# Routed experts written out over four buffers with separate semaphores, and a layout with four neighbouring model dimensions per partition

## The chip, the cores and the metric

The kernel runs on one core of one Trainium2 chip. The metric is the device time of one execution in microseconds (us); three runs are shown as their median. A profiled execution has its own time beside them, with a span that goes from its first to its last instruction. The core has a matrix engine (TensorE, PE), a vector engine (VectorE, DVE), a scalar engine (ScalarE, ACT), a general engine (GpSimd, POOL) and a queue engine (SyncE, SP). Weight loads of the matrix engine are shown apart as PEld.

## The reference

The program computes one transformer layer over 4096 tokens of 512 model dimensions in fp32. The modulation vectors come from a conditioning vector: `mod = silu(c) @ wmod` gives six vectors of 512, a shift and a scale and a gate for each half of the layer. The first half is `x + ga * attention(layernorm(x) * (1 + ca) + sa)`, with 16 query heads of 32 and one shared key and value head, rotary positions and a full softmax. The second half is `x + gb * ffn(layernorm(x) * (1 + cb) + sb)`. Its core, cut to what matters:

```python
scores = softmax(x @ gate_w.T)                    # 16 experts
topk_w, topk_i = top_k(scores, 4)                 # four experts for a token, weights normalised
# each expert takes its first 256 tokens in token order; xg: (16, 256, 512)
gact = silu(einsum('ech,ehi->eci', xg, w_gate))   # 512 -> 352
mid  = gact * einsum('ech,ehi->eci', xg, w_up)
eout = einsum('eci,eih->ech', mid, w_down) * wbuf[..., None]
y = zeros.at[token of the slot].add(eout)
shared = silu(x @ sw_gate) * (x @ sw_up) @ sw_down   # 512 -> 704 -> 512, all tokens
return y + shared
```

## The kernel before

The kernel has five stages, each a block of code of its own for every engine, with a meeting of all engines between them. `project_phase` computes the modulation vectors, normalises the tokens, and projects them to queries, keys and values. `attention_phase` takes 128 units of one head by 512 queries; its loop over blocks of 16 units runs the middle six blocks, and the first and the last block are written out (lines 496 to 505). `route_phase` normalises the tokens again, transposes and modulates them, scores the 16 experts and finds each token's slots. `shared_phase` runs the shared expert and writes each token's normalised row, its number and its 16 weights into `xg`, 256 slots for an expert. `expert_phase` runs the 16 routed experts and adds their results to the output.

Model dimensions are laid over partitions in four chunks: chunk k holds dimensions 128k to 128k+127, one in each partition. The tokens get there by transposes in TensorE (line 275 for the attention, line 961 for the routing, line 1379 for the expert's rows), where the data is the stationary operand, loaded into the array, and the identity matrix is streamed. The weights get there in the transfers, which read them as `(k p) n -> p k n`. The modulation vectors come from line 258, one matmul for each 128 by 128 piece of `wmod`, with the piece as the stationary operand and a single column streamed; lines 940 and 1352 apply them as a scale and a bias per partition. The gate weights of the routing are transposed in line 950.

The expert stage is pipelined over two buffers for each of the row, weight and result tiles. SP issues five transfers for an expert (lines 1297 to 1301): its rows, gate weights, up weights, and the down weights in two pieces. All five count on one semaphore for that buffer. The loads of the first two experts are issued at once. The load of expert e+2 waits for expert e's scaled results and for its row numbers (lines 1309 and 1310).

TensorE's order for expert e is: the hidden matmuls of e (three groups of 128, 128 and 96 columns, gate and up, line 1390), the eight transposes of the rows of e+1 (line 1379, behind the wait of line 1376 for all five transfers of e+1), then the down matmuls of e (line 1401), which need the product of the last group. ScalarE computes the sigmoid of each group (line 1362) and then the modulated columns of e+1 (line 1352). VectorE multiplies (lines 1430 and 1432) and scales the down results by slot weight and gate (line 1438). GpSimd copies the token numbers out of the rows of e+1 (line 1319) after the additions of e-1 have landed, and issues the two indirect transfers that add expert e's results to the output (line 1331). The loop of every engine runs over pairs of experts; its waits compare with register values.

Of the kernel before, what the change touches and what calls it, by code (L numbers as in the profile page):

```python
# [121 lines left out]
def project_phase(nc, sem, kept, x, c, wmod, w_attn, rope, q_parts, k_ext, v_ext):  # L122


    with ExitStack() as ctx:
# [724 lines left out]
def route_phase(nc, sem, kept, gate_w, x2, h_all, n_all, slot_of, weight_of, sw_gate, sw_up, w_in, w_loaded):  # L850


    with ExitStack() as ctx:  # L853
# [45 lines left out]
        def _(sp):  # L899

            def load_shared():
                for w, at in ((sw_gate, 0), (sw_up, FT * P)):
                    sp.dma_start(w_in[:, :, at:at + FT * P], w.rearrange("(k p) n -> p k n", p=P)[:, :, 0:FT * P]).then_inc(w_loaded, 16)
                for w, at in ((sw_gate, 2 * FT * P), (sw_up, 2 * FT * P + FR)):
                    sp.dma_start(w_in[:, :, at:at + FR], w.rearrange("(k p) n -> p k n", p=P)[:, :, FT * P:FS]).then_inc(w_loaded, 16)

# [40 lines left out]
        def _(pe):  # L947
            pe.wait_ge(gate_loaded, 16)
            for k in range(KC):
                last = pe.transpose(ps_g[:, k, :], gate_rows[:, k * P:(k + 1) * P], kept.ident[0:NE, 0:NE])  # L950
# [3 lines left out]
            def turn_tiles(b, tiles):  # L954
                for j in tiles:
# [4 lines left out]
                    for k in range(KC):  # L960
                        last = pe.transpose(ps_t[j % 2][:, k * P:(k + 1) * P], xn[j % 2][:, k * P:(k + 1) * P], kept.ident[:, :])
# [290 lines left out]
def expert_phase(nc, sem, kept, w_gate, w_up, w_down, xg, out):  # L1252
# [3 lines left out]
    FR = FI - (FT - 1) * P  # L1256
    with ExitStack() as ctx:
# [3 lines left out]
        wg = [sb(f"wg{n}", [P, KC, FI]) for n in range(2)]  # L1261
        wu = [sb(f"wu{n}", [P, KC, FI]) for n in range(2)]
        wd = [sb(f"wd{n}", [P, FT, D]) for n in range(2)]
        rows = [sb(f"slot_rows{n}", [P, NSLOT, XW]) for n in range(2)]
# [14 lines left out]
        loaded, added = [sem(f"expert_loaded{n}") for n in range(2)], sem("eout_added")  # L1279
# [3 lines left out]
        LOADS = 5  # L1283
# [5 lines left out]
        def one(ap, e):  # L1289
            return ap[bass.ds(e, 1)].rearrange("a p k n -> p (a k) n")  # L1290
# [4 lines left out]
        def _(sp):  # L1295
            def load(e, n):
                sp.dma_start(rows[n][:, :, :], one(rows_of, e)).then_inc(loaded[n], 16)  # L1297
                sp.dma_start(wg[n][:, :, :], one(wg_of, e)).then_inc(loaded[n], 16)  # L1298
                sp.dma_start(wu[n][:, :, :], one(wu_of, e)).then_inc(loaded[n], 16)  # L1299
                sp.dma_start(wd[n][:, 0:FT - 1, :], one(wd_of, e)).then_inc(loaded[n], 16)  # L1300
                sp.dma_start(wd[n][0:FR, FT - 1, :], w_down[bass.ds(e, 1), (FT - 1) * P:FI, :].rearrange("a p n -> (a p) n")).then_inc(loaded[n], 16)  # L1301
# [12 lines left out]
        def _(pool):  # L1314
            def stage(e, n, loads):

                pool.wait_ge(loaded[n], 16 * LOADS * loads)
                number = rows[n][:, :, D].bitcast(I32)
                pool.tensor_tensor(add_to[n][:, :], number, nothing[:, :], ALU.add).then_inc(to_ready, 1)  # L1319

            def add(e, n, loads, first=False):

                pool.wait_ge(to_ready, e + 1)
                pool.wait_ge(e_ready, NSLOT * (e + 1) + 1)

                if not first:
                    pool.wait_ge(added, 16 * NSLOT * e)
                if loads is not None:
                    stage(e + 1, 1 - n, loads)
                for s in range(NSLOT):  # L1330
                    pool.indirect_dma_start(out=out, out_offset=bass.IndirectOffsetOnAxis(ap=add_to[n][:, s:s + 1], axis=0),  # L1331
                                            in_=e_out[n][:, s, :], in_offset=None, compute_op=ALU.add).then_inc(added, 16)
# [3 lines left out]
            stage(0, 0, 1)  # L1336
            add(0, 0, 1, first=True)
            add(1, 1, 2)
            with pool.Fori(1, NE // 2 - 1) as i:
                for n in range(2):  # L1340
                    add(2 * i + n, n, i + 1 + n)
            add(NE - 2, 0, NE // 2)
            add(NE - 1, 1, None)
# [3 lines left out]
        def _(act):  # L1347
            def modulate(e, n):

                act.wait_ge(turned, e + 1)  # L1350
                for k in range(KC):
                    last = act.activation(cols[n][:, k, :], ps_x[:, k, :], ACT.Identity,  # L1352
# [3 lines left out]
            def hidden(e, n):  # L1356
# [7 lines left out]
            modulate(0, 0)  # L1364
            with act.Fori(0, NE // 2 - 1) as i:
                for n in range(2):
                    hidden(2 * i + n, n)
                    modulate(2 * i + n + 1, 1 - n)
# [138 lines left out]
```

## Time and profile before

| | |
|---|---|
| median of three runs | 4821.15 us (4818.14 to 4821.82) |
| profiled execution, its own time | 4813.21 us |
| span of the profiled execution | 4811.5 us |
| mean granted clock of TensorE | 0.971 of full speed |
| busy share of the span | PE 94%, PEld 56%, DVE 66%, ACT 50%, POOL 70% |
| moved by transfers | 224.74 MB, mean 47 GB/s |
| expert stage | from 4440.4 us to the end of the span |

Times inside the profile are microseconds from the start of the span. A granted clock of 1.00 is the upper of TensorE's two levels, 2.4 GHz, and 0.50 the lower, 1.2 GHz; a value between is a mean over a stretch that has both. The ends of matmuls are modelled, so neighbouring ones overlap a little. Each fp32 matmul leaves two records. The largest groups of the page are those of the attention stage: additions of probabilities in GpSimd (2755.0 us), maxima in VectorE (2509.4 us), exponentials in ScalarE (2066.6 us), and three groups of matmuls (1707.4, 1649.3 and 990.2 us).

### The profile page before, as it was taken

To read this page: it belongs to the slowest core of one execution; us is meant where nothing else is said; L and a number is where in the kernel's file an instruction comes from. 1 tells how busy PE (TensorE), PEld (TensorE's weight loads), DVE (VectorE), ACT (ScalarE), POOL (GpSimd) and SP (SyncE) were. 2 spreads that over 40 slices of the span, in tenths; PEclk is the share of its full clock that TensorE was granted. 3 is DMA by queue.
4 is the path that set the end of the run, shared out by engine and by line. 5 is a ranking of instruction groups with operands and counts; after the bars stand their busy time and mean duration, and the time that the engine had idled before them with its cause. 6 is when DMAs were issued, how large, how long until landed. Compare 5 with 4: busy or idle time off the path is not lost. (4 is left out here: it accounts for less than half of the span.)

```text
span 4811.5 us, 79875 instructions
## 1 busy us (share of the span) xinstructions
PE 4537.0 (94%) x23064; PEld 2716.6 (56%) x23064; DVE 3174.6 (66%) x5606; ACT 2399.4 (50%) x4818; POOL 3344.1 (70%) x1734
## 2 busy tenths in 40 slices
PE   6889999999999999999999999999999759998887
PEld 4546666666666566666666665666666224333655
DVE  4468887787788778878887887888788352221111
ACT  1326666666566666666665665666566420000111
POOL 1339998898899889888988998899889338200111
PEclk9979999999999999999999999999999889999988
DMA  4221110100010010001100100100010231111444
GB/s 154 87 72 43 39 45 24 38 22 24 21 37 23 20 37 23 22 21 37 25 20 19 41 23 20 37 23 23 21 37 19 77 112 46 35 35 60 144 144 116
DMA packets 206438, 224.74 MB, mean 47 GB/s; under 512 B 100221, under 2 KB 116605, under 8 KB 205504
## 3 DMA queue, kind: packets, MB, share of 16 engines
q1 hardware_dynamic: 189584, 195.10, 13.8%
q0 software_dynamic: 14848, 17.12, 1.6%
q10 hardware_dynamic: 1584, 7.47, 0.4%
q8 instruction: 194, 3.18, 0.3%
q14 instruction: 228, 1.87, 0.1%
HBM read 124.31 MB, written 86.07 MB: 44 GB/s over the span
## 5 line engine op out<-in xcount | busy, mean ns | idle before, releaser
L586 POOL TENSOR_TENSOR pool_sum<-pool_sum,probs 128x1024 f32<-128x1024 f32 x1152 | 2755.0, 2391 | 243.7 <-ACT probs L634 151.3
L739 DVE TENSOR_REDUCE chunk_max<-ps_max 128x1 f32<-128x512 f32 x4096 | 2509.4, 682 | 576.7 <-PE ps_max L648 575.7
L634 ACT ACTIVATE probs<-ps_s 128x512 f32<-128x512 f32 x4096 | 2066.6, 624 | 605.7 <-PE ps_s L655 605.5
L655 PE MATMUL ps_s<-q_ext,k_ext 98*128 98x512 f32 x4096 | 1707.4, 417 | 17.3 <-issue 15.9
L648 PE MATMUL ps_max<-k_ext,q_ext 96*128 96x512 f32 x4096 | 1649.3, 405 | 14.5 <-DVE chunk_max L739 9.7
L648 PEld LDWEIGHTS ps_max<-k_ext,q_ext 96*128 96x128 f32 x4096 | 1267.8, 310 | 168.6 <-DVE chunk_max L739 28.0
L655 PEld LDWEIGHTS ps_s<-q_ext,k_ext 98*128 98x128 f32 x4096 | 777.9, 190 | 473.1 <-issue 450.9
L663 PE MATMUL ps_acc<-probs,v_ext 128*32 128x512 f32 x8192 | 990.2, 601 | 1.0 <-ACT probs L634 1.0
L663 PEld LDWEIGHTS ps_acc<-probs,v_ext 128*32 128x32 f32 x8192 | 214.4, 109 | 441.0 <-issue 439.7
L586 POOL TENSOR_TENSOR pool_sum<-probs 128x1024 f32<-128x1024 f32 x128 | 304.0, 2375 | 178.8 <-ACT probs L634 178.6
L676 PE MATMUL ps_s<-probs,v_ext 128*32 128x512 f32 x2560 | 351.3, 592 | 0.0
L611 ACT ACTIVATE sum_copy<-ps_s 128x512 f32<-128x512 f32 x128 | 76.5, 597 | 496.9 <-PE ps_s L676 469.5
L1191 ACT ACTIVATE sig<-ps_g 128x512 f32<-128x512 f32 (+1 forms) x48 | 28.6, 596 | 432.8 <-PE ps_g L1207 432.8
L676 PEld LDWEIGHTS ps_s<-probs,v_ext 128*32 128x32 f32 x2560 | 96.4, 110 | 229.8 <-issue 229.5
L1334 POOL MEMSET nothing<- 128x2 int32 x1 | 0.1, 100 | 320.1 <-POOLq L1099 320.1
L1319 POOL TENSOR_TENSOR add_to<-slot_rows,nothing 128x2 int32<-128x2 int32 x16 | 3.0, 186 | 286.1 <-DVE e_out L1438 275.6
L1217 PE MATMUL ps_d<-sw_dn,mid 128*128 128x512 f32 (+1 forms) x384 | 184.6, 628 | 17.7 <-DVE mid L1241 17.7
L1207 PE MATMUL ps_g<-h_all,sw_in 128*128 x384 | 175.2, 599 | 18.1 <-PEq L853 18.1
L203 POOL TENSOR_TENSOR early<-by_cos,by_sin 128x256 f32<-128x256 f32 x64 | 46.9, 733 | 200.7 <-DVE by_sin L380 200.7
L292 PE MATMUL ps_qkv<-w_attn_sb,h_t 128*128 128x64 f32 (+1 forms) x512 | 152.7, 442 | 24.9 <-ACT h_t L223 24.9
L603 ACT ACTIVATE acc_copy<-ps_acc 128x512 f32<-128x512 f32 x128 | 76.5, 598 | 189.3 <-PE ps_acc L663 179.2
L757 DVE TENSOR_REDUCE weighed<-acc_parts 128x256 f32<-128x1024 f32 x64 | 126.9, 2024 | 41.3 <-DMA acc_parts<-acc_copy 41.3
(173 smaller groups left out, 2539.6 us busy)
## 6 DMA issues: line engine op xcount, KB each, us to landing
acc_parts<-acc_copy SPq DMA_DIRECT2D x512, 64.0 KB, 2.0
q_ext<-q_part SPq DMA_DIRECT2D x384, 64.0 KB, 1.8
q_part<-early SPq DMA_DIRECT2D x16, 1024.0 KB, 5.6
wg<-in_L_ffn_w_gate_dram SPq DMA_DIRECT2D x16, 704.0 KB, 5.2
wu<-in_L_ffn_w_up_dram SPq DMA_DIRECT2D x16, 704.0 KB, 9.7
x_row<-x SPq DMA_DIRECT2D x34, 256.0 KB, 2.7
xg<-blank SPq DMA_DIRECT2D x16, 529.0 KB, 3.1
slot_rows<-xg SPq DMA_DIRECT2D x16, 529.0 KB, 3.8
```

The costliest lines, as they stand in the source:

```text
L292: last = pe.matmul(ps_qkv[n][:, lo:hi], h_t[n][:, k, :], w_sb[:, k, lo:hi], start=(k == 0), stop=(k == KC - 1))
L586: pool.tensor_tensor(pool_sum[n][:, :], before[:, :], probs[i][:, :], ALU.add).then_inc(pool_step, 1)
L603: act.activation(acc_copy[n][:, :], ps_acc[:, :], ACT.Copy).then_inc(acc_copied, 1)
L634: act.activation(probs[j][:, m * BLK:(m + 1) * BLK], ps_s[:, place_of(kt, first), :], ACT.Exp, scale=SCALE).then_inc(exp_done, 1)
L648: pe.matmul(ps_max[:, i % 4, :], q_ext[n][0:QROWS, :].rearrange("r (p j) -> r p j", j=TPB)[:, :, j], k_ext[0:QROWS, part * BLK:(part + 1) ...
L655: pe.matmul(ps_s[:, place_of(kt, first), :], k_ext[:, kt * P:(kt + 1) * P], q_ext[v][:, :], start=True, stop=True).then_inc(s_done, 1)
L663: last = pe.matmul(ps_acc[HD * c:HD * (c + 1), :], v_ext[:, kt, 0:HD], probs[kt // 2][:, (kt % 2) * BLK:(kt % 2 + 1) * BLK], start=(g == 0 ...
L676: last = pe.matmul(ps_s[HD * c:HD * (c + 1), place, :], v_ext[:, 0, HD:2 * HD], moving, start=(i < 4), stop=(i >= len(halves) - 4))
L739: ve.tensor_reduce(chunk_max[n][:, i // CHUNKS, i % CHUNKS:i % CHUNKS + 1], ps_max[:, i % 4, :], AX.X, ALU.max).then_inc(max_done, 1)
L757: ve.tensor_reduce(weighed[:, at], acc_parts[:, :, at].rearrange("p c n -> p n c"), AX.X, ALU.add).then_inc(acc_merged, 1)
L1207: last = pe.matmul(bank[:, :], w_in[:, k, at:at + P], h_all[:, k, bass.ds(b * BLK, BLK)], start=(k == 0), stop=(k == KC - 1))
L1217: last = pe.matmul(ps_d[j % 2][:, :], mid[0:M, f, j * P:(j + 1) * P], w_dn[0:M, f, :], start=(f == 0), stop=(f == FT))
```

## The change

The expert stage is written out: the loops over pairs are gone, every expert has its own instructions, with constant waits. Row tiles and weight tiles get four buffers instead of two; columns, hidden products, results and row numbers keep two. The one semaphore of a buffer becomes three: one for the rows, one for gate and up weights, one for the down weights. The transposes and the row numbers wait for the rows alone, the hidden matmuls wait for the gate and up weights, the down matmuls for the down weights. SP issues the loads of the first four experts at once and that of expert e after the results of e-4. VectorE's scaling of expert e gets a wait of its own for the additions of expert e-2.

The layout of the second half of the layer changes: partition p holds the model dimensions 4p to 4p+3, and chunk k holds the dimensions 4p+k. The transfers read the gate and up weights of the routed experts and of the shared expert as `(p k) n -> p k n`, so that the four rows of a partition are neighbours in memory. The transposes of lines 950, 961 and 1379 take every fourth element of a row, and so does line 258 for the second half's two modulation vectors (chunks 3 and 4). Down weights, gates, `xg` and the attention stay as they are.

```diff
-                        last = pe.matmul(ps_col[:, col:col + 1], wmod_sb[:, k, chunk * D + f * P:chunk * D + (f + 1) * P],
+                        at = slice(chunk * D + f, (chunk + 1) * D, KC) if chunk > 2 else slice(chunk * D + f * P, chunk * D + (f + 1) * P)
+                        last = pe.matmul(ps_col[:, col:col + 1], wmod_sb[:, k, at],
                                          silu_c[:, k:k + 1], start=(k == 0), stop=(k == KC - 1))
...
-                    sp.dma_start(w_in[:, :, at:at + FT * P], w.rearrange("(k p) n -> p k n", p=P)[:, :, 0:FT * P]).then_inc(w_loaded, 16)
+                    sp.dma_start(w_in[:, :, at:at + FT * P], w.rearrange("(p k) n -> p k n", p=P)[:, :, 0:FT * P]).then_inc(w_loaded, 16)
...
-                last = pe.transpose(ps_g[:, k, :], gate_rows[:, k * P:(k + 1) * P], kept.ident[0:NE, 0:NE])
+                last = pe.transpose(ps_g[:, k, :], gate_rows[:, k::KC], kept.ident[0:NE, 0:NE])
...
-                        last = pe.transpose(ps_t[j % 2][:, k * P:(k + 1) * P], xn[j % 2][:, k * P:(k + 1) * P], kept.ident[:, :])
+                        last = pe.transpose(ps_t[j % 2][:, k * P:(k + 1) * P], xn[j % 2][:, k::KC], kept.ident[:, :])
...
+    DEEP = 4
...
-        loaded, added = [sem(f"expert_loaded{n}") for n in range(2)], sem("eout_added")
+        rows_loaded, in_loaded, down_loaded = ([sem(f"{w}_loaded{n}") for n in range(DEEP)] for w in ("erows", "ein", "edown"))
+        added = sem("eout_added")
...
-        wg_of, wu_of = (w.rearrange("e (k p) n -> e p k n", p=P) for w in (w_gate, w_up))
+        wg_of, wu_of = (w.rearrange("e (p k) n -> e p k n", p=P) for w in (w_gate, w_up))
...
-            for n in range(2):
-                load(n, n)
-            with sp.Fori(0, NE // 2 - 1) as i:
-                for n in range(2):
-                    e = 2 * i + n
-
-                    sp.wait_ge(e_ready, NSLOT * (e + 1) + 1)
-                    sp.wait_ge(to_ready, e + 1)
-                    load(e + 2, n)
+            for e in range(NE):
+                n = e % DEEP
+                if e >= DEEP:
+
+                    sp.wait_ge(e_ready, NSLOT * (e - DEEP + 1) + 1)
+                    sp.wait_ge(to_ready, e - DEEP + 1)
+                sp.dma_start(rows[n][:, :, :], rows_of[e]).then_inc(rows_loaded[n], 16)
+                sp.dma_start(wg[n][:, :, :], wg_of[e]).then_inc(in_loaded[n], 16)
+                sp.dma_start(wu[n][:, :, :], wu_of[e]).then_inc(in_loaded[n], 16)
+                sp.dma_start(wd[n][:, 0:FT - 1, :], wd_of[e]).then_inc(down_loaded[n], 16)
+                sp.dma_start(wd[n][0:FR, FT - 1, :], w_down[e, (FT - 1) * P:FI, :]).then_inc(down_loaded[n], 16)
...
-            def turn(e, n, loads):
-                pe.wait_ge(loaded[n], 16 * LOADS * loads)
+            def turn(e):
+                pe.wait_ge(rows_loaded[e % DEEP], 16 * (e // DEEP + 1))
                 for s in range(NSLOT):
                     for k in range(KC):
-                        last = pe.transpose(ps_x[:, k, s * P:(s + 1) * P], rows[n][:, s, k * P:(k + 1) * P], kept.ident[:, :])
+                        last = pe.transpose(ps_x[:, k, s * P:(s + 1) * P], rows[e % DEEP][:, s, k:D:KC], kept.ident[:, :])
                 last.then_inc(turned, 1)
...
+            def hidden(e):
                 pe.wait_ge(cols_ready, e + 1)
+                pe.wait_ge(in_loaded[e % DEEP], 32 * (e // DEEP + 1))
...
+            def down(e):
+                pe.wait_ge(down_loaded[e % DEEP], 32 * (e // DEEP + 1))
                 pe.wait_ge(mid_ready, (e + 1) * FT + 1)
...
+            turn(0)
+            for e in range(NE):
+                hidden(e)
+                if e + 1 < NE:
+                    turn(e + 1)
+                down(e)
...
+                    if e >= 2:
+                        ve.wait_ge(added, 16 * NSLOT * (e - 1))
+                    ve.scalar_tensor_tensor(out=e_out[e % 2][:, s, :], in0=ps_d[s][:, :], scalar=rows[e % DEEP][:, s, D + 1 + e:D + 2 + e],
+                                            in1=kept.gb[:, :], op0=ALU.mult, op1=ALU.mult).then_inc(e_ready, 1)
```

## Rows read from the trace of the kernel before

**Rows 1.** The chain of waits around one expert: start us, us, what.

```profile
4609.49 10.39 DMA wd<-in_L_ffn_w_down_dram
4619.92 1.97 PE ps_x L1379 x8
4621.89 6.95 PE ps_ed L1401 x12
```

**Rows 2.** What TensorE waited for, whole span: us in total, times, longest us.

```profile
PE ps_x L1379 <- DMA wd<-in_L_ffn_w_down_dram: 67.9, 15, 17.6
...
PE ps_s L655 <- issue: 15.9, 5, 3.5
```

**Rows 3.** Stretches: length, busy us (count) by engine, clock, DMA share, GB/s.

```profile
4606.20:4629.00 22.80, 19.26 (x70) 13.25 (x69) 4.04 (x9) 3.08 (x7) 3.29 (x3) 0.85 0.48 142
4629.00:4650.50 21.50, 18.21 (x70) 12.81 (x69) 4.02 (x9) 3.08 (x7) 3.29 (x3) 0.92 0.52 150
4739.50:4759.60 20.10, 16.60 (x70) 11.70 (x69) 4.03 (x9) 3.08 (x7) 3.29 (x3) 1.00 0.55 161
4130.00:4430.00 300.00, 288.96 (x643) 119.95 (x642) 65.71 (x95) 21.82 (x32) 0.00 (x0) 0.98 0.09 31
```

**Rows 4.** The timeline at the start of expert 0: start us, us, engine, line, operation.

```profile
4450.96 1.97 PE L1379 MATMUL ps_x<-ident,slot_rows 128*128 128x128 f32 x8 [17.62 <-DMA wd<-in_L_ffn_w_down_dram]
...
4455.03 3.48 PE L1390 MATMUL ps_gu<-slot_cols,wg 128*128 128x256 f32 x8 [2.11 <-ACT slot_cols L1352]
```

**Rows 5.** The timeline of TensorE from expert 0's last hidden matmuls to expert 1.

```profile
4465.26 1.89 PE L1390 MATMUL ps_gu<-slot_cols,wu 128*96 128x256 f32 x8
4466.99 1.04 PE L1379 MATMUL ps_x<-ident,slot_rows 128*128 128x128 f32 x8
4468.60 5.42 PE L1401 MATMUL ps_ed<-wd,emid 128*128 128x512 f32 x12 [0.58 <-DVE emid L1432]
4473.86 0.38 PE L1390 MATMUL ps_gu<-slot_cols,wg 128*128 128x256 f32 x1
```

**Rows 6.** The timeline of TensorE in expert 15, the last.

```profile
4782.52 1.89 PE L1390 MATMUL ps_gu<-slot_cols,wg 128*128 128x256 f32 x8
...
4794.42 5.42 PE L1401 MATMUL ps_ed<-wd,emid 128*128 128x512 f32 x12 [1.38 <-DVE emid L1432]
```

**Rows 7.** Expert 0's loads: SP's issues, and size and us to landing.

```profile
4440.38 0.38 SPq L1297 DMA_DIRECT2D slot_rows<-xg  x1
...
4441.32 0.50 SPq L1299 DMA_DIRECT2D wu<-in_L_ffn_w_up_dram  x1
...
wu<-in_L_ffn_w_up_dram SPq DMA_DIRECT2D x1, 704.0 KB, 6.9
slot_rows<-xg SPq DMA_DIRECT2D x1, 529.0 KB, 4.0
```

**Rows 8.** The additions to the output, line 1331, whole span.

```profile
DMA to landing us min/median/max: 4.7/7.9/8.9
```

**Rows 9.** VectorE by line: duration ns min/median/max, first and last start, forms.

```profile
L106 DVE TENSOR_TENSOR inv<-stats x2: 214/214/215, 46.5 to 3804.6; 128x32 f32<-128x32 f32 x2
...
L116 DVE TENSOR_TENSOR inv<-inv x2: 192/192/193, 48.7 to 3807.0; 128x32 f32<-128x32 f32 x2
...
L757 DVE TENSOR_REDUCE weighed<-acc_parts x64: 1874/2031/2061, 436.4 to 3775.3; 128x256 f32<-128x1024 f32 x64
```

**Rows 10.** Weight loads: two shapes by busy us and mean ns; routing; modulation.

```profile
L1390 PEld LDWEIGHTS ps_gu<-slot_cols,wg 128*128 128x128 f32 x8 | 1.5, 189 | 0.6 <-issue 0.5
...
L1390 PEld LDWEIGHTS ps_gu<-slot_cols,wu 128*96 128x96 f32 x8 | 1.3, 163 | 0.4
...
L961 PEld LDWEIGHTS ps_x2t<-ident,x2n x128: 137/142/231, 3810.4 to 3869.6; 128*128 128x128 f32 x128
...
24.52 27.38 PEld L258 LDWEIGHTS ps_col<-silu_c,early 128*128 128x128 f32 x128 [24.52 <-DMA early<-in_L_wmod_dram]
```

**Rows 11.** One pass of the routing's loop, a stretch as in rows 3.

```profile
3825.80:3833.20 7.40, 5.72 (x28) 2.82 (x28) 4.73 (x10) 5.70 (x16) 0.00 (x0) 1.00 0.41 138
```

More of the change, by code:

```diff
@@ L1259, in sb @@
             return ctx.enter_context(nc.sbuf_tensor(name, shape, dt))
[L1261 to L1264, printed above, removed]
+        wg = [sb(f"wg{n}", [P, KC, FI]) for n in range(DEEP)]
+        wu = [sb(f"wu{n}", [P, KC, FI]) for n in range(DEEP)]
+        wd = [sb(f"wd{n}", [P, FT, D]) for n in range(DEEP)]
+        rows = [sb(f"slot_rows{n}", [P, NSLOT, XW]) for n in range(DEEP)]
         cols = [sb(f"slot_cols{n}", [P, KC, CAP]) for n in range(2)]
@@ L1295, in _ @@
         def _(sp):
[L1296 to L1301, printed above, removed]
@@ L1313, in _, with stage @@
         @block.gpsimd
         def _(pool):
[L1315 to L1321, printed above, removed]
+            def stage(e):
+                pool.wait_ge(rows_loaded[e % DEEP], 16 * (e // DEEP + 1))
+                number = rows[e % DEEP][:, :, D].bitcast(I32)
+                pool.tensor_tensor(add_to[e % 2][:, :], number, nothing[:, :], ALU.add).then_inc(to_ready, 1)
@@ L1323, in add @@
+            pool.memset(nothing[:, :], 0).then_inc(nothing_ready, 1)
+            pool.wait_ge(nothing_ready, 1)
+            stage(0)
+            for e in range(NE):
                 pool.wait_ge(to_ready, e + 1)
                 pool.wait_ge(e_ready, NSLOT * (e + 1) + 1)
-                if not first:
+                if e:
                     pool.wait_ge(added, 16 * NSLOT * e)
-                if loads is not None:
-                    stage(e + 1, 1 - n, loads)
+                if e + 1 < NE:
+                    stage(e + 1)
@@ L1330, in add @@
                 for s in range(NSLOT):
-                    pool.indirect_dma_start(out=out, out_offset=bass.IndirectOffsetOnAxis(ap=add_to[n][:, s:s + 1], axis=0),
-                                            in_=e_out[n][:, s, :], in_offset=None, compute_op=ALU.add).then_inc(added, 16)
-            pool.memset(nothing[:, :], 0).then_inc(nothing_ready, 1)
-            pool.wait_ge(nothing_ready, 1)
[L1336 to L1341, printed above, removed]
@@ L1342, in _ @@
-            add(NE - 2, 0, NE // 2)
-            add(NE - 1, 1, None)
+                    pool.indirect_dma_start(out=out, out_offset=bass.IndirectOffsetOnAxis(ap=add_to[e % 2][:, s:s + 1], axis=0),
+                                            in_=e_out[e % 2][:, s, :], in_offset=None, compute_op=ALU.add).then_inc(added, 16)
             pool.wait_ge(added, 16 * NSLOT * NE)
@@ L1347, in _, with modulate @@
         def _(act):
-            def modulate(e, n):
+            def modulate(e):
                 act.wait_ge(turned, e + 1)
                 for k in range(KC):
-                    last = act.activation(cols[n][:, k, :], ps_x[:, k, :], ACT.Identity,
+                    last = act.activation(cols[e % 2][:, k, :], ps_x[:, k, :], ACT.Identity,
                                           bias=kept.mod_cols[:, 2, k:k + 1], scale=kept.mod_cols[:, 3, k:k + 1])
                 last.then_inc(cols_ready, 1)
-            def hidden(e, n):
+            def hidden(e):
                 for f in range(FT):
@@ L1387, in hidden @@
                     pe.wait_ge(mid_ready, e * FT + (f if f >= 2 else 1))
-                    for half, w in enumerate((wg[n], wu[n])):
+                    for half, w in enumerate((wg[e % DEEP], wu[e % DEEP])):
                         for k in range(KC):
-                            last = pe.matmul(ps_gu[f % 2][0:M, half, :], w[:, k, f * P:f * P + M], cols[n][:, k, :],
+                            last = pe.matmul(ps_gu[f % 2][0:M, half, :], w[:, k, f * P:f * P + M], cols[e % 2][:, k, :],
                                              start=(k == 0), stop=(k == KC - 1))
                     last.then_inc(gu_done, 1)
-            def down(e, n):
+            def down(e):
+                pe.wait_ge(down_loaded[e % DEEP], 32 * (e // DEEP + 1))
                 pe.wait_ge(mid_ready, (e + 1) * FT + 1)
@@ L1400, in down @@
                         M = P if f < FT - 1 else FR
-                        last = pe.matmul(ps_d[s][:, :], mid[n][0:M, f, s * P:(s + 1) * P], wd[n][0:M, f, :],
+                        last = pe.matmul(ps_d[s][:, :], mid[e % 2][0:M, f, s * P:(s + 1) * P], wd[e % DEEP][0:M, f, :],
                                          start=(f == 0), stop=(f == FT - 1))
                     last.then_inc(d_done, 1)
-            turn(0, 0, 1)
-            with pe.Fori(0, NE // 2 - 1) as i:
-                for n in range(2):
-                    hidden(2 * i + n, n)
-                    turn(2 * i + n + 1, 1 - n, i + 1 + n)
-                    down(2 * i + n, n)
-            hidden(NE - 2, 0)
-            turn(NE - 1, 1, NE // 2)
-            down(NE - 2, 0)
-            hidden(NE - 1, 1)
-            down(NE - 1, 1)
+            turn(0)
+            for e in range(NE):
+                hidden(e)
+                if e + 1 < NE:
+                    turn(e + 1)
+                down(e)
         @block.vector
```

45 lines of the change are left out of this document (17 added, 28 removed).

## The prediction

> **What bounds the kernel now.** I read the page first: TensorE is busy in 94% of the span, so the attention, which no edit touches, stays as it is. What the change can move is the last 371 us, the experts, and I went there by the chain of waits, the list of what TensorE waited for, a table of stretches and the timeline of single experts.
>
> The chain repeats one pattern for each expert [rows 1]: a transfer that lands 10.4 us after the last of its five issues, eight transposes (L1379) and twelve down matmuls (L1401); the scaling of their result (L1438) releases the next load. The reader is to see that nothing else is in it: with two buffers, the load of expert e+2 is issued only when expert e is finished, and one semaphore counts all five transfers, so TensorE may not even transpose the rows until the last piece of the down weights is in. That wait is TensorE's largest in this stage: 67.9 us in 15 pieces, 17.6 of them at the start [rows 2]. The first gate and up matmuls of expert 0 begin at 4455.03, those of expert 15 at 4782.52 [rows 4, 6]: 327.49 us for 15 experts, 21.8 each.
>
> The wait costs twice. A stretch of one expert shows 22.8 us at a granted clock of 0.85, with 19.26 us of TensorE busy; another, where the clock was at 1.00 throughout, has the same work in 16.60 us and takes 20.1 [rows 3]. So about 3.5 us of an expert are idle and the other two or so are matmuls at the lower of the two clock levels, 1.2 GHz, behind that idle time.
>
> **The change part by part.**
>
> *Four buffers.* Load e waits for expert e-4, so it is issued about three periods, over 50 us, before its use. Expert 0's load, issued from 4440.38 on, let TensorE go at 4450.96, 10.6 us later [rows 4, 7]. The transfer engines hold: a share of 0.48 in 22.8 us [rows 3] is 11 us of all sixteen engines per expert, under the 17 us that follow. The transfer leaves the path, and TensorE is late next.
>
> *The period without the wait.* Expert 0 had its data, and expert 15 waits for no next one, so they show it. From the start of expert 15's hidden matmuls to the start of its down matmuls: 4794.42 - 4782.52 = 11.90 us, of which 1.38 is a gap in which TensorE waits for the sigmoid and two multiplications [rows 6]. In expert 0 the next expert's transposes stood in that gap: the hidden matmuls end at 4467.15, the down matmuls start at 4468.60, a gap of 1.45 us although 1.04 us of transposes is in it [rows 5]. I add the 0.07. Down matmuls to the next hidden ones: 4473.86 - 4468.60 = 5.26 us. Sum 17.23 us. The first period keeps its slow start: 4473.86 - 4455.03 = 18.83. So 15 periods are 18.83 + 14 x 17.23 = 260.1 us instead of 327.5: **-67.4 us**.
>
> *A semaphore for each kind of data.* The rows of expert 0 land 4.0 us after their issue at 4440.38, at 4444.4; its up weights 6.9 us after 4441.32, at 4448.2 [rows 7]. The transposes start at 4444.4 instead of 4450.96; from them to the first hidden matmul it is 4.07 us [rows 4]: 4448.5, just after the weights. **-6.5 us.** The loads of experts 2 and 3 queue behind and take nothing from it; they are needed 30 us later.
>
> *Written out.* Register arithmetic and branches go. The new code is read in a straight line. TensorE's only waits for nothing visible in the attention are 15.9 us in 5 pieces of up to 3.5 us [rows 2], at the ends of passes of the block loop; the first and the last block, written out with the same instructions, are not among them. I count 0 for the experts; the upper bound is one such piece per expert, a rival below.
>
> *Added waits.* On VectorE the scaling now waits for the additions of the expert before the last; behind it are that engine's next multiplications, and TensorE after them. An addition lands in at most 8.9 us [rows 8] and has two periods, 34 us, less some 4 us for GpSimd's two issues: 0. It was implied before by the row numbers' wait. If additions took longer than a period, each us more would cost 14. TensorE's waits for input and down weights pass at once when the loads are ahead: 0. SP has nothing behind its wait but later loads.
>
> *Four neighbouring dimensions per partition.* The gate and up weights then come in runs four times as long; hidden by TensorE in any case, 0, and I give it nothing at the start either. The price is that TensorE loads transposed data and part of the modulation weights with a step of 16 bytes between columns: 64 loads in L258, 4 in L950, 128 in L961, 128 in L1379. No row of before shows TensorE reading so. Bounds: from below 0, as the columns are the same and the array may set the pace. From above the nearest rows, VectorE's: an addition over 32 elements takes 214 ns with a step of 24 bytes and 192 without, 0.7 ns an element more, and a reduction over elements 2 KB apart takes 2031 ns for 1024 [rows 9], so some 1.8 ns an element, 0.23 us for 128 columns. On TensorE an ordinary load takes 189 ns for 128 columns and 163 for 96, 0.81 ns a column and some 85 ns fixed; a transpose's load takes 142, so 0.45 ns a column, and the transposes follow each other every 0.11 us [rows 5, 10]. The value nearest to both is that strided transpose loads fall to the pace of ordinary ones, 0.05 us more each, and the ordinary ones of L258 stay. Then an expert's eight cost 0.4 us, in a gap with 0.57 idle: 0. In the routing all 128 are 6.4 us. Of a pass of its loop, 7.4 us, TensorE is busy for 5.7 [rows 11], so about three quarters of them lie on the path: **+5 us**.
>
> The Trainium skill speaks against this edit: "Advanced Engine Details and Errata", section "SBUF Cachelines", says that an access which reaches a new 16-byte line each time pays a penalty, and that two hits per line are wanted. VectorE's rows agree with it; for TensorE no row here shows it. With the full pace of VectorE for it the sum would be that of the first rival, without any penalty 5 us less than mine.
>
> Sum: -67.4 - 6.5 + 5 = **-69 us**. The profiled execution took 4813.2 us (span 4811.5, 1.7 around it) and would take 4744. It is 7.9 us under the median of the runs, 4821.15; the saving is in one stage, so I take it from the median: **4752 us**.
>
> **The rivals.**
>
> *Strided loads cost what VectorE's reads cost:* one every 0.23 us instead of 0.11. An expert's eight then take 1.04 + 8 x 0.12 = 2.0 us, 0.4 more than the 1.04 + 0.57 that are free: 14 x 0.4 = 5.6. The routing, three quarters of 128 x 0.12: 11.5. L258: its 128 loads take 27.38 us [rows 10], 0.21 each, and 64 of them 0.02 more: 1. Together 18, so 4747 + 18 = 4765 us; with 85 ns fixed on top of each, 4781. For it: VectorE. Against it: a rate of one column in 0.8 ns that TensorE asks for on ordinary loads is half of what it takes in transposes, so there is some room.
>
> *The clock does not come back.* The wait goes, but the matmuls keep the mean speed they have now, 18.7 us busy per expert (19.26 and 18.21 in neighbours) instead of 16.6: 14 x 2.1 = 30, so 4782 us. For it: experts at 0.85 and 0.92. Against: 0.98 in the 300 us of the shared expert, with TensorE as busy, and 1.00 in the routing, with gaps as small [rows 3, 11].
>
> *Straight code is fetched late.* One such piece, 15.9 / 5 = 3.2 us, per expert: 15 x 3.2 = 48, so 4800 us. Against it, the written-out blocks of the attention.
>
> *Slower.* The strided loads alone would have to eat the whole gain. On the path are 64 of L258, about 96 of the routing, and 8 x 14 of the experts less 0.57 us of gap each: 272x - 8 > 74 from x = 0.30 us on, a load of 0.41 us or 3.2 ns a column. At 0.45 us (x = 0.34) it would be 272 x 0.34 - 8 - 74 = +10, 4831 us. Against it: 1.8 ns is the worst that any row shows.
>
> *It does not do what it says:* if load e+4 waited for something later than expert e, the old period would return. SP's only waits are the scaling of e-4 and its row numbers; I give this no chance of its own.
>
> **How the numbers follow.** Forecast 0.55, strided loads 0.25, clock 0.09, fetch 0.05, slower 0.03, a mixture that leaves no difference 0.03. The forecast's own range, 4740 to 4760, has strided loads that cost nothing (-5), the 4 us by which the runs of before differ, and the 5 us that a clock of 0.98 would cost in the experts (4% of 260 us at half speed, so 2% lost). To hold 8 in 10 the range goes on to the strided loads' upper end and the clock: 4740 to 4783. A measurement of this kernel can tell about 0.2%, 10 us, from no change: faster 0.94, same 0.03, slower 0.03.
>
> **What would show it.** Right: TensorE's wait for the down weights before L1379 is gone, hidden matmuls of neighbouring experts start 17.2 us apart at a clock near 1.00, the first at about 4448 (if the earlier stages end where they did), and the weight loads of the four strided lines go from 0.14 to about 0.19 us (ordinary ones in L258 stay). Wrong: loads of 0.23 us and more there, a routing loop over 8.2 us, idle put down to issue within the experts, or periods set by GpSimd's additions.

## The result, and the profile after

The changed kernel takes 4745.55 us (median of four runs, 4742.82 to 4746.4). The kernel before, run beside it, took 4821.48 us (4818.14 to 4822.96). The ratio is 0.9842 with a 95% interval from 0.9826 to 0.9858: 76 us less, where 4752 us had been forecast. The profiled execution after took 4746.4 us, with a span of 4744.7 and a mean granted clock of 0.977.

The chain that ended last, by line, on the page of the changed kernel:

```profile
PE 6%; issue 0%; DMA 0%; POOL 0%; ACT 0%; DVE 0%; POOLq 0%
PE ps_gu L1372 4%; PE ps_ed L1384 2%; PE ps_x L1360 0%; DMA slot_rows<-xg 0%; POOL out_dram L1326 0%; ACT slot_cols L1336 0%; DVE e_out L1416 0%; POOLq L1322 0%
```

The reader is to see what is missing. The transfer that stood in the chain once for each expert [rows 1] is down to one load of rows at the start, and the chain now runs through the hidden matmuls (line 1390 of before is now 1372), the down matmuls (1401 is now 1384) and the transposes (1379 is now 1360).

What TensorE waited for in the expert stage after (line, releaser, us in total, times, longest):

```profile
PE ps_x L1360 <- DMA slot_rows<-xg: 11.0, 1, 11.0
PE ps_ed L1384 <- issue: 8.5, 16, 1.4
```

The 67.9 us for the down weights [rows 2] are gone. What is left per expert is the half microsecond before the down matmuls. Stretches of two neighbouring experts and of most of the stage (length, busy us and count by engine, clock, DMA share, GB/s):

```profile
4612.70:4629.88 17.18, 16.71 (x69) 11.99 (x69) 4.04 (x8) 3.08 (x7) 3.29 (x3) 1.00 0.64 189
4629.88:4647.06 17.18, 16.71 (x69) 12.00 (x69) 4.04 (x8) 3.08 (x7) 3.29 (x3) 1.00 0.63 188
4480.00:4720.00 240.00, 233.40 (x951) 167.46 (x951) 56.05 (x112) 43.13 (x98) 45.66 (x43) 1.00 0.57 165
```

Where an expert took 20.1 to 22.8 us at a clock of 0.85 to 1.00 [rows 3], each takes 17.18 now, and the clock is at its upper level from 4480 to 4720 us. The timeline of TensorE in expert 0 (start us, us, engine, line, operation, idle time before it):

```profile
4456.20 3.59 PE L1372 MATMUL ps_gu<-slot_cols,wg 128*128 128x256 f32 x8 [2.02 <-ACT slot_cols L1336]
...
4468.26 1.12 PE L1360 MATMUL ps_x<-ident,slot_rows 128*128 128x128 f32 x8
4469.85 5.39 PE L1384 MATMUL ps_ed<-wd,emid 128*128 128x512 f32 x12 [0.47 <-issue]
```

The first hidden matmuls begin 8.0 us after the stage's first instruction (4448.2) instead of 14.6 after it (4440.4), and those of expert 15 at 4715.62. So the two profiled executions compare like this: start of the stage -6.6 us; fifteen periods 327.49 to 4715.62 - 4456.20 = 259.42, which is -68.1; the last expert +0.1; the stages ahead of it +7.8, of which 6.3 in the routing (121.6 to 127.9) and 1.4 up to the projection's first matmul (69.8 to 71.2). The sum is -66.8, the difference of the spans. The medians differ by 76 because the profiled execution of before was one of its shorter ones, 8.3 us under the median. Over all sets the kernel before took from 4808.07 to 4830.51 us, at mean granted clocks of 0.972 down to 0.968, and the changed kernel from 4742.82 to 4752.49, at 0.976 to 0.978: the change took away most of the spread too. Where the longer runs of before lose their time is not shown, as only one of them has a trace.

### The profile page after: what moved, and what is told of

Read it like the earlier page. It is cut to its first block and busy times, and to the rows that moved or that the text cites. A ratio compares the mean times of both kernels' runs of the same rounds, so it can differ in the third digit from the quotient of the medians.

```text
span 4744.7 us, 79438 instructions
## 1 busy us (share of the span) xinstructions
PE 4521.3 (95%) x23064; PEld 2709.0 (57%) x23064; DVE 3173.3 (67%) x5606; ACT 2399.2 (51%) x4818; POOL 3345.3 (71%) x1734
## 3 DMA queue, kind: packets, MB, share of 16 engines
q1 hardware_dynamic: 177296, 195.10, 13.8%
```

## The experiments

Two edits could each have removed the wait, more buffers or separate semaphores, and the forecast had credited the buffers with nearly all of it. So the main question was which one does it. The second was whether the lost clock comes from idle time as such; the third what the layout and the writing out are worth. The table has all runs; the stage is the expert stage of the profiled execution, 371.1 us before and 296.5 after.

| run | what it is | median (lowest to highest) | ratio to before [95%] | stage |
|---|---|---|---|---|
| one_semaphore | changed kernel, one semaphore a buffer | 4753.49 (4752.31 to 4755.14) | 0.9859 [0.9844, 0.9874] | 302.1 |
| two_buffers | changed kernel, two buffers | 4749.01 (4748.4 to 4751.83) | 0.9852 [0.9837, 0.9867] | 296.1 |
| loop_split | kernel before, three semaphores | 4746.48 (4742.95 to 4750.87) | 0.9843 [0.9829, 0.9856] | 299.2 |
| after_again | changed kernel | 4749.86 (4746.43 to 4752.49) | 0.9850 [0.9837, 0.9864] | 296.5 |
| idle_kept | changed kernel, idle time put back | 4817.36 (4809.45 to 4821.43) | 0.9986 [0.9976, 0.9995] | 367.2 |
| old_layout | changed kernel, old layout | 4750.16 (4747.6 to 4751.05) | 0.9853 [0.9838, 0.9868] | 297.8 |
| layout_only | kernel before, new layout | 4814.66 (4806.49 to 4823.24) | 0.9987 [0.9978, 0.9996] | 357.6 |
| written_out | kernel before, written out | 4814.0 (4805.11 to 4828.63) | 0.9987 [0.9977, 0.9997] | 368.8 |
| down_early | changed kernel, finer wait for products | 4737.24 (4736.42 to 4738.65) | 0.9824 [0.9811, 0.9837] | 285.6 |
| loop_split_early | kernel before, three semaphores, finer wait | 4731.66 (4730.09 to 4742.77) | 0.9817 [0.9804, 0.9831] | 284.6 |

The changed kernel itself came out at 4745.55 and at 4749.86 in two sets, so 4 us between sets mean nothing.

**One semaphore, four buffers.** The four buffers stay; all five loads count on one semaphore again, and the waits for input and down weights go.

```diff
-        rows_loaded, in_loaded, down_loaded = ([sem(f"{w}_loaded{n}") for n in range(DEEP)] for w in ("erows", "ein", "edown"))
+        loaded = [sem(f"expert_loaded{n}") for n in range(DEEP)]
...
-                pe.wait_ge(rows_loaded[e % DEEP], 16 * (e // DEEP + 1))
+                pe.wait_ge(loaded[e % DEEP], 80 * (e // DEEP + 1))
...
-                pe.wait_ge(in_loaded[e % DEEP], 32 * (e // DEEP + 1))
-                pe.wait_ge(down_loaded[e % DEEP], 32 * (e // DEEP + 1))
```

> The changed kernel with four buffers but one semaphore for all five loads of a buffer, as before; TensorE's transposes and the row numbers wait for all of them. If four buffers alone take the wait away, every load but the first is complete long before it is wanted: the experts stay 17.2 us apart, and only the first start is later, by 6.5 us: 4752 us. If it was the separate semaphores that took it away, the experts go back to about 21 us: about 4810 us.

Its TensorE waits in the expert stage:

```profile
PE ps_x L1360 <- DMA wd<-in_L_ffn_w_down_dram: 16.9, 1, 16.9
PE ps_ed L1382 <- DVE emid L1406: 7.8, 16, 1.4
```

The wait for the down weights is there once, for expert 0, and for no other expert. Four buffers alone remove the periodic wait; what is lost against the changed kernel is the start, where the first hidden matmuls begin 13.8 us into the stage instead of 8.0.

**Two buffers, three semaphores.**

```diff
-    DEEP = 4
+    DEEP = 2
```

> The changed kernel with two buffers instead of four; the three semaphores, the written-out code and the layout stay. Theory of the prediction: the load was issued too late, and four buffers take it off the path. With two it is issued after expert e for e+2 again; if that alone makes the wait, the experts are about 21 us apart and the time is about 4812 us (only the earlier start of 6.5 us is left). Rival: with separate semaphores two buffers are enough. Counted from the start of expert e+1's hidden matmuls, the load of e+2 is issued after 1.3 us; rows land 4 us later, gate and up weights about 8 to 10 us later, the last down weights about 13 us later, at 5, 11 and 14 us; they are needed at 10.4, 17.2 and 29 us. Then no wait is left, the experts stay 17.2 us apart, and the time is 4746 us, that of the changed kernel.

A stretch over most of the stage (columns as above):

```profile
4480.00:4720.00 240.00, 233.40 (x952) 167.45 (x951) 56.57 (x112) 43.16 (x98) 45.63 (x43) 1.00 0.63 189
```

It is the row of the changed kernel once more, 233.40 us of TensorE in 240 at full clock. The third and fourth buffer are worth nothing that these runs can tell. In the steady state separate semaphores alone do what four buffers alone do.

**Three semaphores in the kernel before.** Everything else stays: loops, two buffers, old layout.

```diff
-                pe.wait_ge(loaded[n], 16 * LOADS * loads)
+                pe.wait_ge(rows_loaded[n], 16 * loads)
...
-            def hidden(e, n):
+            def hidden(e, n, loads):
                 pe.wait_ge(cols_ready, e + 1)
+                pe.wait_ge(in_loaded[n], 32 * loads)
...
-            def down(e, n):
+            def down(e, n, loads):
+                pe.wait_ge(down_loaded[n], 32 * loads)
```

> The kernel before with one edit only: the semaphore of a buffer becomes three (rows, gate and up weights, down weights), and TensorE waits for each where it uses it. Loops over pairs, two buffers and the old layout stay. If the separate semaphores are enough and writing out is worth nothing, the experts are 17.2 us apart and the time is that of two buffers and of the old layout in the runs so far: 4749 to 4751 us. If the code in a straight line had a part in it, the returns of the loop show: 3.2 us for each of 7 returns would be 22 us more, 4772 us. If two buffers were enough only with the longer runs of the new layout, part of the wait comes back: with down weights landing 13 us after the start of the load there is still room, so I give that little.

The whole gain, with a few lines: -77 us. The reason is in the times at which each piece is used. First SP's issues of one expert's load in this kernel, then TensorE from the transposes of that expert's rows to its first hidden matmuls (timeline), then the loads with their size and median us from issue to landing:

```profile
4598.15 0.38 SPq L1297 DMA_DIRECT2D slot_rows<-xg  x1
...
4599.18 0.46 SPq L1299 DMA_DIRECT2D wu<-in_L_ffn_w_up_dram  x1
...
4600.61 0.39 SPq L1301 DMA_DIRECT2D wd<-in_L_ffn_w_down_dram  x1
```

```profile
4607.27 1.04 PE L1379 MATMUL ps_x<-ident,slot_rows 128*128 128x128 f32 x8
4608.89 5.42 PE L1403 MATMUL ps_ed<-wd,emid 128*128 128x512 f32 x12 [0.58 <-DVE emid L1434]
4614.14 1.89 PE L1391 MATMUL ps_gu<-slot_cols,wg 128*128 128x256 f32 x8
```

```profile
wu<-in_L_ffn_w_up_dram SPq DMA_DIRECT2D x16, 704.0 KB, 9.9
slot_rows<-xg SPq DMA_DIRECT2D x16, 529.0 KB, 3.8
...
wd<-in_L_ffn_w_down_dram SPq DMA_DIRECT2D x16, 192.0 KB, 10.3
```

The rows are wanted at 4607.27, 9.1 us after their issue, and take 3.8. The up weights are wanted 15.0 us after their issue, and take 9.9. The last piece of the down weights lands at about 4610.9; it is wanted only by that expert's down matmuls, some 12 us behind its first hidden ones, but the old wait asked for it at 4607.27: that is 3.6 us of idle time in every expert, the 3.5 of before.

The Trainium skill has the rule behind this ("DMA: Bandwidth & Descriptors", section "Rules for kernel authors"): issue the transfer early, compute, and wait on its semaphore late. The trace agrees: here only the waits were moved, not one issue, for 77 us.

**Idle time put back.** VectorE writes four scratch tiles after an expert's last product, and TensorE waits for these before the next transposes. Nothing waits for a transfer that did not before.

```diff
+                if e:
+                    pe.wait_ge(idle_over, e)
...
+                if e + 1 < NE:
+                    for j in range(4):
+                        last = ve.memset(pad[:, j, :], 0.0)
+                    last.then_inc(idle_over, 1)
```

> The changed kernel with an idle time put back that has no transfer in it: after the last product of each expert VectorE writes four scratch tiles (0.48 us each), and TensorE waits for them before the next transposes, so it stands idle for some 3.4 us as in the kernel before. If the idle time itself brings the clock down, the experts show a granted clock of 0.85 to 0.92 and are 21 to 22 us apart, as before: about 4811 us. If the slower matmuls of before came from the transfers beside them, the clock stays near 1.00 and an expert is 10.4 + 3.4 + 1.1 + 5.4 = 20.3 us: 4746 + 15 x 3.1 = 4792 us.

TensorE's wait, two neighbouring stretches of one expert each, and the down matmuls in each of the two (timeline), all of this kernel:

```profile
PE ps_x L1364 <- DVE pad L1416: 54.5, 15, 3.6
```

```profile
4550.00:4571.74 21.74, 18.11 (x73) 12.41 (x72) 5.98 (x12) 3.08 (x7) 3.29 (x3) 1.00 0.49 149
4571.74:4594.57 22.83, 19.20 (x70) 13.20 (x68) 5.98 (x12) 3.08 (x7) 3.29 (x3) 0.85 0.47 142
```

```profile
4566.58 5.32 PE L1388 MATMUL ps_ed<-wd,emid 128*128 128x512 f32 x12
...
4587.64 7.09 PE L1388 MATMUL ps_ed<-wd,emid 128*128 128x512 f32 x12
```

Idle time of 3.6 us before every expert's transposes, with the data long there, brings back the kernel before: 4817.36 us, a clock of 0.85 in one expert and 1.00 in the next, the same twelve matmuls in 7.09 us and in 5.32. The stage grew by 70.7 us. Of these, 47 are idle time (54.5, less the 8.5 - 1.4 = 7.1 us of small gaps that it covers), and the other 23 are slower matmuls. The wait did cost twice, and the second price is that of idle time, not of a transfer.

**Old layout in the changed kernel.** All six places of the layout go back, as in

```diff
-        wg_of, wu_of = (w.rearrange("e (p k) n -> e p k n", p=P) for w in (w_gate, w_up))
+        wg_of, wu_of = (w.rearrange("e (k p) n -> e p k n", p=P) for w in (w_gate, w_up))
...
-                        last = pe.transpose(ps_x[:, k, s * P:(s + 1) * P], rows[e % DEEP][:, s, k:D:KC], kept.ident[:, :])
+                        last = pe.transpose(ps_x[:, k, s * P:(s + 1) * P], rows[e % DEEP][:, s, k * P:(k + 1) * P], kept.ident[:, :])
```

> The changed kernel with the old layout (one dimension of each chunk per partition, no strided reads, weight rows of 1408 bytes in the transfers). If strided weight loads cost 0.05 us each in the routing, as predicted, it is 5 us faster than the changed kernel: 4741 us. The trace of the changed kernel shows loads of 0.210 us instead of 0.142, but a routing pass only 0.19 us longer, and 1.1 us more in the modulation: by that 2 to 3 us faster, 4743 us. If the longer runs make up for it, equal or slower, 4746 to 4750 us. By the first rival of the prediction, strided loads at VectorE's pace, 18 us faster: 4728 us.

By the price of the strided loads alone it would have been 2 to 5 us faster. It is 0.3 us above the changed kernel's second set and 4.6 above the first, so the medians show no price of the new layout. In the experts the period is 17.18 us with either layout. Over all profiled executions the routing took 121.6 to 125.7 us with the old layout (five, mean 123.2) and 124.4 to 129.7 with the new (seven, mean 126.6). The price of the layout there is about 3 us by these means.

**The layout alone in the kernel before** (the same six places the other way).

> The kernel before with the layout alone (four neighbouring dimensions per partition); loops, two buffers and one semaphore stay. The load ends on the path here, so longer runs could show a gain: gate and up weights are 1408 of the 2641 KB of a load that takes 10.6 to 13 us. If runs of 5632 bytes move faster than runs of 1408, by a fifth say, the load is 1.2 us shorter and 15 experts give 18 us back: 4805 us. If not, only the strided loads are left: 2 to 5 us slower, 4824 to 4827 us; at VectorE's pace 18 slower, 4840 us.

The loads of the up weights in the kernel before, and in this one (us from issue to landing):

```profile
DMA to landing us min/median/max: 6.9/9.7/11.8
```

```profile
DMA to landing us min/median/max: 6.5/7.5/10.7
```

The longer runs show in the up weights, but little of that reaches TensorE, which waits here for the last piece of the down weights: its median goes from 10.4 to 10.1 us, and that of the gate weights from 5.2 to 5.1. TensorE's wait for the down weights goes from 67.9 to 60.8 us, and the profiled stage is 13.5 us shorter. The medians differ by 7 us (0.13%), with runs spread over 17 us, so neither the size nor the cause of a gain is settled.

**Written out alone**: the code of the change with `DEEP = 2`, one semaphore and the old layout.

```diff
-    DEEP = 4
+    DEEP = 2
...
-                pe.wait_ge(rows_loaded[e % DEEP], 16 * (e // DEEP + 1))
+                pe.wait_ge(loaded[e % DEEP], 80 * (e // DEEP + 1))
```

> The kernel before with the writing out alone: every expert has its own code and constant waits, with two buffers, one semaphore and the old layout. If the loop cost nothing, the wait for the last piece of the down weights stands where it stood and the experts stay 21 to 22 us apart: 4821 to 4824 us, as before. If the registers and branches were a part of it, 16 experts show it: 0.5 us each would be 8 us less.

TensorE still waits for the down weights, 66.1 us in 15 pieces, and the profiled stage is 2.3 us shorter. The median is 6 us below that of before in a set where before itself ran from 4808.07 to 4829.51: what writing out is worth, if anything, stays open.

**A finer wait for the products.** The down matmuls wait for each group's product, not for all three ahead of the first.

```diff
-                pe.wait_ge(mid_ready, (e + 1) * FT + 1)
...
+                        if s == 0:
+                            pe.wait_ge(mid_ready, e * FT + f + 2)
```

> The changed kernel with one more edit: the down matmuls of an expert wait for each of the three groups of products where they use it, not for all three at their start, so the first four records run while the last group is still in ScalarE and VectorE. In the trace of the changed kernel TensorE is idle for 0.47 us before each expert's down matmuls and for 1.43 us in the last expert: 15 x 0.47 + 1.4 = 8.4 us less, 4737 us. If something else is late at once (the scaled results of the expert before, or the columns of the next), less than half of it: 4742 us or more.

The timeline of TensorE between two experts of this kernel:

```profile
4602.25 1.12 PE L1360 MATMUL ps_x<-ident,slot_rows 128*128 128x128 f32 x8
4603.20 5.32 PE L1385 MATMUL ps_ed<-wd,emid 128*128 128x512 f32 x12
4608.36 1.89 PE L1372 MATMUL ps_gu<-slot_cols,wg 128*128 128x256 f32 x8
...
4618.72 1.11 PE L1360 MATMUL ps_x<-ident,slot_rows 128*128 128x128 f32 x8
```

The gap of 0.47 us is gone, and the period is 4618.72 - 4602.25 = 16.47 us instead of 17.18. That is 0.71 us, more than the idle time alone: the down matmuls start 0.95 us behind the transposes' start instead of 1.59, so the two groups, whose ends are modelled, now overlap by 0.17. This is the next 11 us of the stage, where 8.4 had been expected, and TensorE has no idle time left between these experts.

**The best of the runs: three semaphores and the finer wait in the kernel before**, that is the edits of the third and the last experiment, with loops, two buffers and the old layout.

> The kernel before with two edits: three semaphores for a buffer instead of one, and the down matmuls wait for each group of products where they use it. Loops, two buffers and the old layout stay. In the changed kernel the second edit took 8 to 12 us, and the gap that it closes is the same here: 4738 us, as fast as the changed kernel with it. If two buffers are too few for the shorter period of 16.7 us (the load of e+2 is needed 1 us sooner for an expert, its up weights 15 us after the issue instead of 16, and land after about 11), a wait for the weights shows in TensorE's list: each us of it would be 14 us.

```profile
4500.00:4700.00 200.00, 200.00 (x829) 143.23 (x828) 49.32 (x98) 39.13 (x89) 39.42 (x36) 1.00 0.68 198
```

In this stretch TensorE is busy all the time at full clock, with loops and two buffers. At 4731.66 us it is the fastest median of all, 14 and 18 us below the changed kernel's two; from down_early, 5.6 us above it in another set and inside its spread, it is not told apart. No wait for weights shows. The period is 16.39 us against the 16.47 of down_early: the transposes take 1.04 us with the old layout and 1.12 with the new, and once TensorE has no gap to hide them in, these 0.08 us an expert are paid.

## Why the prediction was right, and where it was not

**The bound and the period: right.** 259.42 us for fifteen periods stand against the forecast's 260.1, 17.18 against 17.23 for one, 18.88 against 18.83 for the first. The period was put together from the two experts of before that had no wait, and these were good witnesses. Both terms of the wait's price came back, the idle time and the clock. The forecast's last step was less good: it took the saving off the median, as if the 7.9 us by which the median of before lay above its profile would stay. They did not, and so the median came out 6.5 us under the 4752 while the profiled execution, 4746.4, came out 2 us over its 4744.

**"Four buffers": the gain is real, its cause was named too narrowly.** This step gave the -67.4 us to the buffers, because load e+4 is issued three periods ahead. one_semaphore shows that this is enough, but two_buffers and loop_split show that it isn't needed. The old wait came from two things together: a load issued only after expert e, and a semaphore that made the first user of expert e+2 wait for the last piece. The step read the chain's transfer, 10.4 us from the last issue [rows 1], as a transfer too late for the kernel, when it was too late only for the transposes. Rows 7 had the clue: rows in 4.0 us, up weights in 6.9.

**"A semaphore for each kind": right at the start, too small as a whole.** The first hidden matmuls stand at 8.0 us into the stage, 8.1 had been worked out: -6.6 for -6.5. But the term was sized for expert 0 alone; by itself the edit carries the whole 77.

**"Written out" and "Added waits": 0, as far as the runs can tell.** The additions to the output after (line 1326):

```profile
DMA to landing us min/median/max: 4.7/8.9/10.2
```

At most 10.2 us, against 34 that they may take, so the new wait in VectorE costs nothing. One sign that the prediction named as wrong did appear: idle time put down to issue within the experts, 8.5 us in 16 pieces. It was a bad sign to name. The same gap is put down to the product of the last group in loop_split, 8.2 us in 14 pieces, and it goes when that wait is made finer. It is the gap of before [rows 5], not late code.

**"Four neighbouring dimensions": the term was mis-sized, in both of its parts.** Weight loads of the routing's transposes after (ns min/median/max, first and last start), then TensorE's modulation matmuls before and after (busy us, mean ns, idle before):

```profile
L962 PEld LDWEIGHTS ps_x2t<-ident,x2n x128: 195/210/230, 3811.9 to 3875.4; 128*128 128x128 f32 x128
```

```profile
L258 PE MATMUL ps_col<-silu_c,early 128*128 128x1 f32 x128 | 27.5, 352 | 24.5 <-DMA early<-in_L_wmod_dram 24.5
```

```profile
L259 PE MATMUL ps_col<-silu_c,early 128*128 128x1 f32 x128 | 28.7, 362 | 24.7 <-DMA early<-in_L_wmod_dram 24.7
```

The record of a strided transpose load takes 210 ns where one of neighbouring columns took 142 [rows 10]: +0.07 us, where 0.05 had been taken. In the modulation, where no price had been expected, the loads' own records did not grow (medians of 333 ns before, 331 after), but the 64 strided ones and their matmuls together took 1.2 us more, 19 ns each. The Trainium skill ("Advanced Engine Details and Errata", section "SBUF Cachelines") has it that an access which reaches another 16-byte line each time is penalised; the trace agrees for TensorE, with 68 ns on a transpose's load and 19 on a load of the modulation with its matmul.

But a dearer load went with a cheaper pass of the routing's loop than forecast. TensorE's timeline over one pass of its loop before, then over passes after:

```profile
3849.63 1.09 PE L961 MATMUL ps_x2t<-ident,x2n 128*128 128x128 f32 x8
...
3852.06 0.63 PE L961 MATMUL ps_x2t<-ident,x2n 128*128 128x128 f32 x4 [0.91 <-DVE x2n L1016]
3853.46 0.63 PE L961 MATMUL ps_x2t<-ident,x2n 128*128 128x128 f32 x4 [0.77 <-DVE x2n L1016]
...
3857.56 1.09 PE L961 MATMUL ps_x2t<-ident,x2n 128*128 128x128 f32 x8
```

```profile
3827.30 1.23 PE L962 MATMUL ps_x2t<-ident,x2n 128*128 128x128 f32 x8
...
3829.83 0.72 PE L962 MATMUL ps_x2t<-ident,x2n 128*128 128x128 f32 x4 [0.86 <-DVE x2n L1017]
3831.23 0.72 PE L962 MATMUL ps_x2t<-ident,x2n 128*128 128x128 f32 x4 [0.68 <-ACT h_all L941]
...
3835.42 1.23 PE L962 MATMUL ps_x2t<-ident,x2n 128*128 128x128 f32 x8
...
3843.53 1.23 PE L962 MATMUL ps_x2t<-ident,x2n 128*128 128x128 f32 x8
...
3853.34 1.23 PE L962 MATMUL ps_x2t<-ident,x2n 128*128 128x128 f32 x8
```

A pass was 7.93 us before, and the stretch of rows 11, at 7.40 us, was cut short of a whole pass. After, it is 8.11 to 8.12. The 68 ns are on the record of a load; TensorE's matmuls pay less: eight transposes take 1.23 us instead of 1.09, and four take 0.72 instead of 0.63, some 20 ns each. Of these 0.32 us in a pass, the waits for VectorE and ScalarE ahead of the last two tiles give back 0.14. So a pass pays 0.19 us, and six of them 1.1 us, not 5. The step that failed priced a transpose by the length of its load's record, and "three quarters on the path" took a busy share for a share of the path.

Two passes of this execution are longer still, 3853.34 - 3843.53 = 9.81 us at a granted clock of 0.83 and another of 9.73 at 0.82; in the last pass the eight matmuls behind the transposes take 5.30 us instead of 3.61. Together these are 5.0 us, and in no pass of before was the clock under 1.00. But the old layout has such passes too (loop_split, old_layout and loop_split_early begin with one of 9.63 us at 0.82): 4 of 30 in its five profiles, against 14 of 42 in the seven of the new. At 1.7 us each, and with the 1.1 us of the transposes, this makes up the 3 us between the means of the two layouts. Why the clock falls there, and whether the layout brings it on, is not settled. So the direct price is 1.1 + 1.2 = 2.3 us, and the profile's +6.3 and +1.4 came near the forecast's +5 by luck, mostly through something that had not been counted.

In the experts the eight transposes take 1.12 us instead of 1.04, and the gap behind them 0.47 instead of 0.58: hidden, as forecast. "I give it nothing" for the longer runs was right in this kernel; what they bring where a load is on the path, layout_only leaves open.

**The rivals.** Loads at VectorE's price (one every 0.23 us, 18 us in all) fall, but not by the length of the loads, since 210 ns is as near to 230 as to the forecast's 190: what speaks against them is that eight transposes take 1.12 us in an expert instead of 2.0, and a pass without the clock's fall 8.12. (The 4781 of that rival is 4783 by the prediction's own rows, 85 ns on each of 96 + 112 loads.) "The clock does not come back" falls with 1.00 in 240 us. "Straight code is fetched late" (3.2 us an expert) falls with gaps of 0.47. "Slower" would have wanted loads of 0.41 us.

## What to carry to other kernels

Before a stage gets more buffers, look at what each semaphore counts: one that counts transfers used at different times makes the earliest user wait for the last of them, and splitting it moved 77 us here without moving the issue of a single transfer. A wait per expert of 3.5 us on a busy TensorE is to be priced with the matmuls behind it at the lower clock, which here added half as much again. And a step that lengthens a busy engine costs only where the timeline shows nothing waiting on others behind it; neither a share of busy time nor the length of a load's record says that.

## What the runs showed of the hardware

- Idle time alone takes the clock: 3.6 us before each expert's transposes, with no transfer awaited, gave granted clocks of 0.85 to 1.00 by turns, while gaps of 0.47 us at the same places left it at 1.00 over 240 us.
- TensorE's fp32 weight loads do pay for a step of 16 bytes between columns, but the matmuls pay less than the records show: the record of a transpose's load went from 142 to 210 ns and the transposes from 1.09 to 1.23 us for eight, some 20 ns each; ordinary loads kept their records, and a load with its one-column matmul took some 19 ns more.
- Runs four times as long in memory let the 704 KB of the up weights land in a median of 7.5 us instead of 9.7; the 704 KB of the gate weights, issued just before them, landed in 5.1 instead of 5.2.
